# Attention block on one core: setup reordered by the first pair's needs, group statistics through memory

### What does this kernel compute?

```python
# x: (16, 512, 32, 32) f32; 32 groups of 16 channels, 8 heads of 64
h = group_norm(x, norm_w, norm_b)          # mean and variance over 16 channels x 1024 pixels
qkv = einsum('oc,bcl->bol', qkv_w, h.reshape(B, C, L)) + qkv_b
q, k, v = ...                              # (B, 8, 1024, 64) each
attn = softmax(einsum('bnqd,bnkd->bnqk', q, k) * 64 ** -0.5)
h = einsum('bnqk,bnkd->bnqd', attn, v)
return einsum('oc,bcl->bol', proj_w, h) + proj_b + x
```

### What does the change do?

The six x tiles are loaded first, and the key and query weights ahead of the value and projection weights. Group statistics no longer go through TensorE: the six numbers of each half channel that `bn_stats` gives are written to memory, read back so that each partition holds those of all 16 channels of its group (192 numbers), and one `bn_aggr` yields mean and variance of the group, in the setup and for every later tile; the two matmuls of each tile, and the waits of TensorE around them, are gone. In the setup, normalising and scaling of weight rows are done by ScalarE, and the low part of the first four x tiles by VectorE. TensorE first transposes only the key and query blocks of pair 0, makes its key and query products and eight maxima, and then the rest: ten blocks, the value products, two maxima, and the last four blocks (the output projection).

```diff
@@ -72,6 +73,7 @@
     K0, K1, Q0, Q1, V0, V1, O0, O1 = range(8)
     FIRST = ((0, K0), (0, Q0), (0, K1), (0, Q1), (0, V0), (0, V1), (1, K0))
+    ROW_ORDER = (4, 0, 5, 1, 2, 3, 6, 7, 8, 9, 10, 11, 12, 13, 14, 15)
     RANK = {K0: 1, Q0: 2, K1: 3, Q1: 4}
     MAXES_AHEAD = 10
...
+        def group_home(m):
+            if m.loop is not None or m.k >= AHEAD:
+                return group_stats[:]
+            first = 12 * MEMBERS * (m.k % 2)
+            return (x_res[0], x_res[1], y_tile[0])[m.k // 2][:, first : first + 12 * MEMBERS]
         rows = key_sums_all[:, 0:2].rearrange("p i h l -> p (i h l)").rearrange("p (r c) -> p r c", r=4)
...
+            for m in range(AHEAD):
+                sp.dma_start(x_home(m), x_tiles[m, :, :]).then_inc(s_x_first[m], 16)
             sp.dma_start(rows[:, NORM_W, :], norm_w.rearrange("(a c) -> a c", a=1).to_broadcast([P, C])).then_inc(s_setup_in, 16)
             sp.dma_start(rows[:, NORM_B, :], norm_b.rearrange("(a c) -> a c", a=1).to_broadcast([P, C])).then_inc(s_setup_in, 16)
+            qkv_rows = qkv_w.rearrange("(t p) c -> p t c", p=P)
+            def load_rows(part):
+                sp.dma_start(w_rows(CT * part), qkv_rows[:, CT * part : CT * (part + 1), :]).then_inc(s_w_in[part], 16)
+            load_rows(1)
...
             with nc.allow_non_contiguous_dma(reason="biases, once"):
...
             sp.dma_start(ident[:], ident_in).then_inc(s_setup_in, 16)
-            sp.dma_start(group_mean[:], group_in).then_inc(s_setup_in, 16)
+            load_rows(2)
+            sp.dma_start(w_rows(3 * CT), proj_w.rearrange("(t p) c -> p t c", p=P)).then_inc(s_w_in[3], 16)
+            def statistics_out(m):
+                wait_passed(s_bn, m.at(2, 2))
+                place = m.k if m.k < AHEAD and m.loop is None else 0
+                sp.dma_start(channel_stats[place, :, :, :], stats[:, place, :, :]).then_inc(s_cdram, 16)
+            def statistics_in(m):
+                place = m.k if m.k < AHEAD and m.loop is None else 0
+                of_groups = channel_stats[place, :, :, :].rearrange("(g o c) a s -> g o (c a s)", o=1, c=MEMBERS)
+                sp.dma_start(group_home(m), of_groups.to_broadcast([P // MEMBERS, MEMBERS, 12 * MEMBERS])).then_inc(s_gstats, 16)
             for m in range(AHEAD):
-                sp.dma_start(x_home(m), x_tiles[m, :, :]).then_inc(s_xn, 16)
-            qkv_rows = qkv_w.rearrange("(t p) c -> p t c", p=P)
-            for part in (2, 0, 1):
-                sp.dma_start(w_rows(CT * part), qkv_rows[:, CT * part : CT * (part + 1), :]).then_inc(s_w_in[part], 16)
-            sp.dma_start(w_rows(3 * CT), proj_w.rearrange("(t p) c -> p t c", p=P)).then_inc(s_w_in[3], 16)
+                statistics_out(Step(None, m))
...
+            for m in range(AHEAD):
+                statistics_in(Step(None, m))
             sp.wait_ge(s_vscale, 1)
             with nc.allow_non_contiguous_dma(reason="scales and biases, once"):
...
                 maxima_in(t, 1)
+                if norm:
+                    statistics_out(t + AHEAD)
+                    wait_passed(s_cdram, (t + AHEAD).at(16, 16))
+                    statistics_in(t + AHEAD)
                 if proj:
...
@@ -420,30 +454,18 @@
         @block.tensor
         def _(pe):
-            pe.wait_ge(s_setup_in, 16 * 6)
-
-            def group_product(m, n=1):
-
-                pe.wait_ge(s_stats, m.at(1, n))
-                pe.matmul(tiles[2][:, 0, 0:n], group_mean[:], mean_var[:, 0:n, 0], start=True, stop=True).then_inc(s_gmean, n)
-
-            def group_spread(m, n=1):
...
-                pe.matmul(tiles[2][:, 0, 8 : 8 + n], group_mean[:], spread[:, 0:n], start=True, stop=True).then_inc(s_gvar, n)
-
-            group_product(Step(None, 0), AHEAD)
-            group_spread(Step(None, 0), AHEAD)
-            pe.wait_ge(s_vareps, AHEAD)
-
-            for t in range(RT):
...
+            def transposed_rows(first, last):
+                for n in range(first, last):
+                    pe.wait_ge(s_wrow, n + 1)
+                    if n >= 2:
+                        pe.wait_ge(s_wlo, n - 1)
+                    for c in range(CT):
+                        mm = pe.transpose(tiles[1 + n % 2][:, 0, c * P : (c + 1) * P], w_row(ROW_ORDER[n])[:, c * P : (c + 1) * P], ident[:])
+                    mm.then_inc(s_wt, 1)
+                pe.wait_ge(s_wlo, last)
...
+            def first_products(first, last):
+                for use, (target, group) in list(enumerate(FIRST))[first:last]:
+                    if use >= 2:
+                        side_read(Step(None, FIRST[use - 2][0]), FIRST[use - 2][1])
+                    side_product(Step(None, target), group, turns[use % 2])
+            def first_maxima(first, last):
+                for n in range(first, last):
+                    if n >= 3:
+                        pe.wait_ge(s_maxed, n - 2)
+                    max_tile(0, n // 8, n % 8, tiles[n % 3])
+                pe.wait_ge(s_maxed, last)
+            transposed_rows(0, 2)
             pe.wait_ge(s_hlo, CT)
-            for use, (target, group) in enumerate(FIRST):
-                if use >= 2:
-                    side_read(Step(None, FIRST[use - 2][0]), FIRST[use - 2][1])
-                side_product(Step(None, target), group, turns[use % 2])
+            first_products(0, 4)
             pe.wait_ge(s_qkhi, 4)
-            for n in range(MAXES_AHEAD):
-                if n >= 3:
-                    pe.wait_ge(s_maxed, n - 2)
-                max_tile(0, n // 8, n % 8, tiles[n % 3])
+            first_maxima(0, 8)
+            transposed_rows(2, 3 * CT)
+            first_products(4, len(FIRST))
+            first_maxima(8, MAXES_AHEAD)
+            transposed_rows(3 * CT, RT)
...
                         pe.wait_ge(s_zrow, t.at(1))
-                    if p == 2 and norm:
-                        pe.wait_ge(s_spread, (t + AHEAD).at(1, 1))
-                    if p == 3 and norm:
-                        pe.wait_ge(s_vareps, (t + AHEAD).at(1, 1))
...
                         key_totals(t - 1, 1 - par, tiles[2])
-                    if p == 1 and norm:
-                        last_of_tile_2(t, p, qkv)
-                        group_product(t + AHEAD)
-                    if p == 2 and norm:
-                        last_of_tile_2(t, p, qkv)
-                        group_spread(t + AHEAD)
                     side_of(t, 2 * p + 1)
...
-            for m in range(AHEAD):
+            def first_normalise(m):
+                act.wait_ge(s_nbias_first, 1)
+                act.activation(x_home(m), x_home(m), ACT.Identity, bias=norm_bias[:, m : m + 1], scale=rstd[:, m : m + 1]).then_inc(s_xnorm, 1)
                 normed_high(Step(None, m), x_home(m))
-            for t in range(RT):
-                act.wait_ge(s_wt, t + 1)
-                act.activation(w_hi[:, :, t * P : (t + 1) * P], tiles[1 + t % 2][:, 0, :].rearrange("p (c r) -> p c r", c=CT),
+            def scaled_rows(n):
+                t = ROW_ORDER[n]
+                act.wait_ge(s_rowinv, 1 if t < 2 * CT else t // CT)
+                act.activation(w_row(t), w_row(t), ACT.Copy, scale=row_inv[:, t : t + 1]).then_inc(s_wrow, 1)
+            def high_rows(n):
+                t = ROW_ORDER[n]
+                act.wait_ge(s_wt, n + 1)
+                act.activation(w_hi[:, :, t * P : (t + 1) * P], tiles[1 + n % 2][:, 0, :].rearrange("p (c r) -> p c r", c=CT),
                                ACT.Copy).then_inc(s_whi, 1)
...
-                act.activation(var_eps[:, 0:1], tiles[2][:, 0, 8:9], ACT.Identity, bias=eps[:, 0:1]).then_inc(s_vareps, 1)
+            def mean_and_variance(m):
+                act.wait_ge(s_stats, m.at(1, 1))
+                act.activation(var_eps[:, 0:1], mean_var[:, 0, 1:2], ACT.Identity, bias=eps[:, 0:1]).then_inc(s_vareps, 1)
+                act.activation(neg_mean[:, 0:1], mean_var[:, 0, 0:1], ACT.Copy, scale=-1.0).then_inc(s_nmean, 1)
             def normalise(m, x_tile):
...
-            for use, (target, group) in enumerate(FIRST):
-                side_out(use, Step(None, target), group, turns[use % 2])
+            def first_out(use):
+                side_out(use, Step(None, FIRST[use][0]), FIRST[use][1], turns[use % 2])
+            for m in range(CT):
+                first_normalise(m)
+            for n in range(2):
+                scaled_rows(n)
+            for n in range(2):
+                high_rows(n)
+            for use in range(4):
+                for n in (2 + 2 * use, 3 + 2 * use):
+                    if n < 2 * CT:
+                        scaled_rows(n)
+                first_out(use)
+            for m in range(CT, AHEAD):
+                first_normalise(m)
+            for n in range(2 * CT, 3 * CT):
+                scaled_rows(n)
+            for n in range(2, 3 * CT):
+                high_rows(n)
+            for use in range(4, len(FIRST)):
+                first_out(use)
+            for n in range(3 * CT, RT):
+                scaled_rows(n)
```

(184 more changed lines are left out.)

3 lines of the change are left out of this document (removed).

### Where does the old version spend its time?

The page is one execution under the profiler, slowest core; times in us unless marked ns, Lnnn a source line. Parts: engine busy times, 40 slices in busy tenths (PEclk is TensorE's granted clock), DMA queues, the critical chain, the costliest instruction groups (busy, mean ns, idle before and its releaser), DMA issues.

```text
span 3527.7 us, 60488 instructions
## 1 busy us (share of the span) xinstructions
PE 3417.7 (97%) x23864; PEld 1442.6 (41%) x23864; DVE 2773.9 (79%) x2807; ACT 1993.5 (57%) x2409; POOL 2709.4 (77%) x1388
## 2 busy tenths in 40 slices
PE   1899999999999999999999999999999999999999
PEld 1443444444444444444444444444444444444443
DVE  7688877777877877877877877877877777877776
ACT  1355655555555555655555555555555555555554
POOL 1278878878878878878878878878878878877775
PEclk9999999999999999999999999999999999999999
DMA  2011221222221221222221222222222221221212
GB/s 97 19 49 37 59 69 55 55 73 55 56 72 55 57 71 55 58 70 55 59 69 55 56 72 55 56 72 55 56 72 55 56 72 55 57 71 43 57 53 90
DMA packets 214715, 212.23 MB, mean 60 GB/s; under 512 B 122017, under 2 KB 122273, under 8 KB 214433
## 3 DMA queue, kind: packets, MB, share of 16 engines
q1 hardware_dynamic: 214432, 208.37, 21.2%
HBM read 173.15 MB, written 34.61 MB: 59 GB/s over the span
## 4 chain that ended last, share of the span: by engine, by line
PE 91%; DVE 3%; DMA 2%; SPq 1%; ACT 1%; issue 1%; POOL 0%; DVEq 0%; POOLq 0%
PE pv L555 26%; PE side L453 10%; PE side L455 9%; PE side L454 9%; PE tile L498 8%; PE tile L539 6%; PE tile L543 6%; PE tile L541 6%; PE side L465 3%; PE side L467 3%; PE side L466 3%; PE tile L564 2%; DMA z_cols<-z_rows 1%; DVE prob_all L1009 1%; SPq L349 1%
## 5 line engine op out<-in xcount | busy, mean ns | idle before, releaser
L1134 POOL TENSOR_TENSOR key_sums_all<-key_sums_all,prob_all 128x1024 f32<-128x1024 f32 x765 | 1808.2, 2364 | 418.6 <-ACT prob_all L758 364.4
L758 ACT ACTIVATE prob_all<-prob_all,exp_bias 128x1024 f32<-128x1024 f32 x1024 | 1173.2, 1146 | 1007.6 <-DVE prob_all L1009 991.5
L993 DVE TENSOR_REDUCE neg_max<-tile 128x2 f32<-128x1024 f32 x1024 | 1250.9, 1223 | 604.9 <-PE tile L498 604.3
L1009 DVE TENSOR_TENSOR prob_all<-tile,shift 128x1024 f32<-128x1024 f32 x1024 | 1218.8, 1211 | 30.2 <-DMA shift<-neg_rows 21.1
L555 PE MATMUL pv<-prob_all,v 128*64 128x512 f32 x4096 | 936.4, 599 | 0.3 <-ACT o_raw L784 0.3
L555 PEld LDWEIGHTS pv<-prob_all,v 128*64 128x64 f32 x4096 | 270.8, 136 | 540.0 <-issue 527.9
L1131 POOL TENSOR_TENSOR key_sums_all<-prob_all 128x1024 f32<-128x1024 f32 x128 | 302.6, 2364 | 160.6 <-ACT prob_all L758 160.6
L498 PE MATMUL tile<-k_hi,q_hi 64*128 64x512 f16 x2048 | 410.5, 398 | 15.5 <-DVE neg_max L993 13.1
L539 PE MATMUL tile<-q_hi,k_hi 64*128 64x512 f16 x2048 | 389.5, 377 | 8.3 <-DVE prob_all L1009 8.3
L453 PE MATMUL side<-h_hi,w_hi 128*128 128x512 f16 x1016 | 389.2, 383 | 1.4 <-DVE w_lo L942 1.4
L541 PE MATMUL tile<-q_lo,k_hi 64*128 64x512 f16 x2048 | 389.2, 376 | 0.0
(11 more groups left out here) (124 smaller groups left out, 3320.4 us busy)
## 6 DMA issues: line engine op xcount, KB each, us to landing
shift<-neg_rows SPq DMA_DIRECT2D x256, 256.0 KB, 4.1
denom<-inverse_sums SPq DMA_DIRECT2D x256, 128.0 KB, 3.0
x_res<-in_x SPq DMA_DIRECT2D x120, 256.0 KB, 4.9
out_y<-y_tile SPq DMA_DIRECT2D x120, 256.0 KB, 3.9
x_norm<-in_x SPq DMA_DIRECT2D x58, 512.0 KB, 3.8
z_cols<-z_rows SPq DMA_DIRECT2D x256, 2.0 KB, 2.1
prob_all<-in_L_conv_qkv_w SPq DMA_DIRECT2D x3, 1024.0 KB, 13.0
o_hi<-in_x SPq DMA_DIRECT2D x4, 512.0 KB, 5.9
```

Of the source, the lines that this page charges most:

```text
L758: act.activation(prob[u % SLOTS], prob[u % SLOTS], ACT.Exp, bias=exp_bias[:, 0:1], scale=SCALE).then_inc(s_exp, 1)
L993: dve.tensor_reduce(neg_max[qh][:, :, j, kh], bank[:], AX_X, ALU.max, negate=True).then_inc(s_maxed, 1)
L1009: dve.tensor_tensor(prob[u % SLOTS], bank[:], shift[qh][:], ALU.add).then_inc(s_sub, 1)
L1134: pool.tensor_tensor(acc, acc, prob[u % SLOTS], ALU.add).then_inc(s_pool, 1)
```

### How fast was the old version?

| what | value |
|---|---|
| median of 3 runs | 3526.58 us (3525.24 to 3527.08) |
| the profiled execution | 3529.52 us, span 3527.7 us |
| PE busy over the span | 3417.7 us (97%) |
| DVE, ACT, POOL busy | 79%, 57%, 77% |
| PE busy in the stretch 400 to 1000 us | 599.28 us of 600 |
| PE busy in the stretch 0 to 80 us | 10.01 us |
| x tiles landed, statistics of six tiles begin (DVE) | 17.19 us |
| folding one part of four weight blocks, 25.04 to 32.53 us (DVE) | 7.5 us |
| six small DVE operations on 128x8, 56.14 to 66.77 us; five of them beside POOL's subtractions | 2.04 to 2.08 us each of the five |
| the same kind of operation on 128x4 with POOL idle | 0.17 us |
| splitting the 16 blocks (PE, ACT, DVE in turn) | 68.13 to 96.72 us |

### What was expected?

TensorE, busy 599.28 of 600 us in a steady stretch, was taken to set the time once the pairs run. Group matmuls 28 us plus setup 17 us gave 45 us saved: 3482 us, 3465 to 3502 in 8 of 10.

### What happened to the run time?

Run time went down by 0.73%.

| what | before | changed |
|---|---|---|
| median of 4 runs each | 3526.83 us (3525.24 to 3528.08) | 3501.58 us (3499.66 to 3502.38) |
| ratio | | 0.9927, 95% interval 0.9912 to 0.9942 |
| span of the profiled execution | 3527.7 us | 3499.7 us |
| a pair, mean of 53 intervals from the fifth pair on | 52.93 us | 52.46 us |

A forecast was written before the change was run, and what follows sets the result against it.

The forecast's parts named there:

- TensorE's time for two small matmuls in each pair: Steady pairs: removing two group matmuls per tile saves 0.25 us each over fifty-eight tiles, 29 us, counted as 28.
- The 0.30 us ahead of the group matmul: TensorE in a steady pair: the gap before the group matmul, said to be what any change of operand costs.
- strongest danger: Steady pairs: late statistics hold VectorE's scores up, 1 us lost in each of 58 pairs, about 3547 us; slower 0.03.
- The step that failed is the setup: Setup before pair 0: two blocks split ahead and normalising on ScalarE start it near 117 us against 131.7, gaining 17 us.
- The 15 us: Setup from 102 us to pair 0 near 117: TensorE waits for VectorE's weight folding, 7.5 us, and last four splits, 6.
- wait of 3.3: End of the setup: the 3.3 us wait for the shifts' transfer goes, as pair 0 starts with its shifts there.
- the group statistics: Early setup: statistics back from memory, behind the bulk of the loads, at 34 us; TensorE's first product at 53.

### Why was the prediction right in its direction, and nearly twice too large?

The main cause of the measured 25 us is TensorE's time for two small matmuls in each pair. The forecast read it right: TensorE was busy 599.28 of 600 us, the next product stood 0.25 us behind the group matmul, and nothing else filled that place. (The 0.30 us ahead of the group matmul were rightly not counted: in the changed kernel they stand between the score and the product. They are not what any change of operand costs, as the forecast says; between products of one shape it is 0.21 to 0.22 us.) Each pair makes one group of eight matmuls for its sums over keys, and over the 53 intervals between these groups from the fifth pair on, 24.6 us were saved. With two such matmuls, and their wait for the bank, put back into the changed kernel, those intervals cost 23.4 us again and the kernel took 3522.74 us, beside 3524.69 for the kernel before. With only the matmuls taken out of the kernel before, which then normalises each channel by itself, it took 3499.77 us against 3524.69. That is 24.9 us of the 25 to 27 that the whole change brought.

The size of this term was a little off, 28 us forecast (two times 0.25 us for 58 tiles is 29) and 24.6 measured: a pair is 0.46 us shorter, not 0.50, and the first pairs gain nothing. Those without an output projection take 50.5 us before, and no less after; TensorE was busy only 95.0 of 100 us there (245 to 345 us). The matmuls counted about half in them: 50.27 us in two pairs with them alone taken out, 50.7 with them put back into the changed kernel. What takes the other half back in the changed kernel was not separated.

The forecast's strongest danger, that statistics through memory would come late and hold VectorE up, did not come about. In a steady pair the transfer back is issued at 991.43 us, 5.0 us ahead of the aggregation at 996.46, and VectorE does not wait for it. The aggregation of 192 numbers takes 1.01 us on an engine that has time left, and against the kernel that had neither matmuls nor the way through memory the changed one loses at most 1.6 us in 53 pairs. The saving does not need a cheap replacement, only one on engines that do not set the pace.

The step that failed is the setup: 17 us forecast, 3.2 us measured up to the fifth pair (5.0 in a second profile of the same kernel), with some 2 us of chance in either. The measured median, 3501.58 us, still lay within the stated range of 3465 to 3502, by 0.4 us. That is luck: the upper end of the range is about what the matmuls' gain alone gives, and nothing in the forecast of the setup led there. That forecast said that with two blocks split ahead the first scores would start at 117 us. They started at 127.1, against 131.7 before. The stages, each as forecast and as measured:

| stage of the setup | forecast | measured |
|---|---|---|
| first product at | 53 us | 57.0 us |
| from there to the eighth maximum | 26 us | 25.8 us |
| splitting ten blocks, to the first value product | 12 us | 13.8 us |
| value and key products, two maxima | 11 us | 14.6 us |
| folding, scaling and splitting the last four blocks | 15 us | 15.8 us |

The 15 us are the forecast's times, 102 to 117 us; the two terms that it names for them, 7.5 and 6 us, make 13.5. And its 17 us are 14.7 at the first scores and a wait of 3.3 behind them, which make 18.

The 4 us at the start begin with the group statistics. They came back from memory at 35.7 us, 1.7 later than forecast, and the six aggregations, for which the forecast names no time, took 5.4 us, where six of 12 numbers had taken 0.57 before. All normalising waits for them:

```profile
35.68 3.66 DVE L942 BATCH_NORM_AGGREGATE mean_var<-x_res 128x2 f32<-128x192 f32 x4 [7.81 <-DMA y_tile<-channel_stats]
39.26 1.84 DVE L942 BATCH_NORM_AGGREGATE mean_var<-y_tile 128x2 f32<-128x192 f32 x2
41.20 0.17 DVE L947 TENSOR_SCALAR neg_mean<-mean_var 128x6 f32<-128x6 f32 x1
```

From here VectorE works without a pause until the first product. Before, it had sat idle for 7.81 us, and the folding of the query weights, 7.5 us from 41.36 us on, stood behind the wait, though these weights, issued by 6.1 us, had landed by 20 us (no load of weights took over 13.9 us). What it would give to fold them in that idle time was not tried; by these times it is an estimate of up to 7 us.

The products behind the ten splits took longer mainly because TensorE was then at half its clock: 2.7 of the 3.6 us over the forecast. The windows of TensorE's granted clock (the third number from the end) of the changed kernel:

```profile
60.00:80.00 20.00, 13.60 (x58) 4.81 (x56) 14.09 (x15) 13.54 (x18) 4.26 (x2) 0.87 0.10 25
80.00:100.00 20.00, 13.21 (x74) 10.62 (x73) 9.96 (x14) 6.08 (x11) 0.00 (x0) 0.50 0.20 55
100.00:120.00 20.00, 8.01 (x83) 5.93 (x81) 10.80 (x16) 2.50 (x4) 0.00 (x0) 0.76 0.00 1
```

The first value product ran from 96.68 to 101.78 us, 5.1 us at 1.2 GHz; the second, nearly all at 2.4 GHz, took 2.9. Before, both stood right behind the dense key and query products and ran at full clock, 2.7 us each. In the changed kernel the clock falls at 75 us (0.99 granted from 72.5 to 75, 0.50 from 75 to 77.5), where TensorE begins to wait for VectorE between the maxima, stays at 1.2 GHz through the ten transposes, and rises only within the second value product. The Trainium skill, TensorE: Matmul & The Clock Gate (What's actually happening), says that the array is throttled by default and that activity releases the throttle. The rows agree: behind the pauses the granted clock is 0.50 and 128-column matmuls start 0.107 us apart at 97 us; once the first value product has kept the engine busy it is 1.00, and they start 0.055 us apart at 104.

Last, the forecast counted as saved on top the wait of 3.3 us for the transfer that brings the maxima back from memory as `shift`. It was nearly free: before, TensorE made scores for two banks and VectorE a maximum while the transfer was under way. From the first scores to the fifth pair's sums over keys it is 267.0 us before, with the wait (131.7 to 398.7). Without it, it is 268.4 us in the changed kernel (127.1 to 395.5), 267.3 in its second profile (126.4 to 393.7), each with one slow pair in it whose cause is open, and 266.1 where no pair was slow (117.0 to 383.1, with the folding of the projection weights moved). So at most 0.9 us of the 3.3 shows. A wait at a seam is worth only what the engines could not do during it.

Beneath the sizes lies one error of view. The new order takes 14 of 16 blocks out of the way of the first product, and that came 39.7 us earlier. But in either kernel all 16 blocks are split before pair 0 runs, and each split goes through TensorE, ScalarE and VectorE in turn: 28.6 us for 16 blocks before, with folding in between, and 13.8 us for the ten behind the maxima. Moving it shortens nothing unless it is laid under other work. Only the eight maxima's transfer and some folding of weights were so covered, and the order alone is worth 4.5 us at most: with all 16 blocks split first and the rest of the new setup kept, the kernel took 3503.35 us against 3498.89, and that kernel had a wait of 6.1 us amid its splits that neither of the others has. Where work was really laid under other work, it paid in full: with the folding of the projection weights moved into the 11.6 us in which VectorE sat idle, the first scores came at 117.0 us and the kernel took 3486.61 us, 38 us less than before. The last four blocks are first used by the output projection in the fifth pair; laying their splits under the first pairs was not tried.

### What carries over to other kernels?

When one engine is full, time its small operations by the start of the next one, not by their durations, and multiply by the stretches where it really sets the pace; a replacement may cost more on an engine that has room (here 0.80 us more of VectorE for 0.46 us of TensorE in each pair). When a setup is reordered, measure the gain at the last point where all its work must be done, not at the first product: what moves from ahead of one landmark to behind it is worth nothing until some engine's idle time takes it in. So look, in the timeline of the new order, for an engine that idles just before it does what the others wait for.

### What did the runs show of the hardware?

Aggregating statistics took VectorE 0.21 us for 12 numbers per partition and 1.01 us for 192, some 4.4 ns for each further number; in the setup that lay on the path, in the 53 steady pairs it cost at most 1.6 us in all.

Small operations of VectorE suffered beside GpSimd. Before, five on 128x8 took 2.04 to 2.08 us each while GpSimd subtracted tiles of 128x1024; in the changed kernel GpSimd is idle then, and the same operations take 0.17 us:

```profile
48.93 0.17 DVE L981 TENSOR_TENSOR bias<-bias_w,bias_in 128x8 f32<-128x8 f32 x1
```

The Trainium skill, SBUF — State Buffer (Who interferes with whom), says that a VectorE instruction with two inputs in SBUF contends with a GpSimd instruction that reads SBUF, for a shared port pair that is an exclusive lock. The rows agree for the three of the five operations that have two inputs (2.08, 2.04 and 2.04 us): each lasts about as long as one subtraction (2.1 to 2.3 us). The other two have one input, which that sentence does not cover, and were held as long, 2.05 us each; why, no run here shows.

Issuing the two bias transfers, 4 bytes apiece, held the issuing engine 3.24 and 7.48 us when they stood behind 5.8 MB of loads; ahead of the loads they had taken 0.43 and 0.73 us. The transfers of the statistics were issued behind them, from 20.0 us on, though their last input was ready at 12.5:

```profile
6.11 3.24 SPq L323 DMA_DIRECT2D bias_in<-in_L_conv_qkv_b  x1
9.38 7.48 SPq L324 DMA_DIRECT2D bias_in<-in_L_conv_proj_b  x1
...
20.01 3.23 SPq L333 DMA_DIRECT2D channel_stats<-stats  x6
```

What moving them would give was not tried. Nor was the cause of the one pair of 53.5 us in the changed kernel's first profile settled (51.6 in the second); with the folding moved it took 50.5.
